# y statistics from DMA-transposed 16-bit planes instead of TensorE transposes, with a new order of projections and a ring for x1

### What is the reference?

```python
h = layernorm(x) * (1 + ca) + sa
q, v = h @ Wq.T, h @ Wv.T                  # 16 heads of 16
state = scan(state * decay + v)            # along the 1024 tokens of a batch
y = layernorm(q * state) * ln_gamma + ln_beta
x = x + ga * ((y * silu(h @ Wg.T)) @ Wo.T)
h = layernorm(x) * (1 + cb) + sb
d = square(relu(h @ W_fc.T)) @ W_proj.T    # 256 -> 1024 -> 256
x = x + gb * spikes(d) / 5                 # five threshold steps on d
```

### What was edited?

- For 13 tiles (2 to 14) y is no longer turned on TensorE. ScalarE splits y into its two 16-bit halves (planes), with the tokens reordered; SyncE stores the planes in memory and a transposing DMA brings them back as tokens in SBUF. VectorE takes the statistics of y there.
- TensorE's order in a slot: queries directly behind values, then the output projection, then hidden chunks 2 and 3. PSUM buffers change owner: values, output sums and x1 tokens use `pair[0]`, queries and gates `pair[1]`. The output projection so waits for both halves of the scan.
- VectorE's order: the scan, z's low part and q times state come ahead of spike passes 3 and 4; the low part of m comes ahead of normalising y; statistics of x come ahead of those of y.
- The last spike pass writes its count over `drive` in PSUM, and the final residual reads it there and writes over x1, which is now a ring of 4 tiles; `result` is gone.
- No engine loop: all slots are written out.

```diff
+            def planes_to_memory(t):
+                n = t - FIRST["y"]
+                wait(sp, y_tok_in, 16 * n)
+                sp.wait_ge(planes_ready, H * n + H)
+                sp.dma_start(y_planes.rearrange("(k p j) t -> p k (j t)", k=H, j=2),
+                             planes.rearrange("p h j t -> p h (j t)")).then_inc(planes_out, 16)
+            def planes_to_tokens(t):
+                n = t - FIRST["y"]
+                wait(sp, stats_ready["y"], t)
+                sp.wait_ge(planes_out, 16 * n + 16)
+                sp.dma_start_transpose(y_tok.rearrange("p c d -> p c d").bitcast(U16), y_planes)\
+                    .then_inc(y_tok_in, 16)
...
+            def y_to_planes(s):
+                n = s + A - FIRST["y"]
+                wait(act, planes_out, 16 * n)
+                wait(act, y_ready, s + A + 1)
+                for j in range(2):
+                    nc.scalar.activation(
+                        planes[:, :, j, :].rearrange("q h (c p) -> q h c p", c=C),
+                        y[:, :, :].bitcast(U16).rearrange("q h (p c j) -> q j h c p", c=C, j=2)[:, j, :, :, :],
+                        ACT.Copy).then_inc(planes_ready, 1)
...
# vector, slot
                 if live(s, E):
+                    spike_pass(s, 1)
+                if live(s, B) and not last_z:
                     gated(s)
...
                 if live(s, E):
-                    spike_pass(s, 1)
                     spike_pass(s, 2)
+                if live(s, A) and not starts(s):
+                    scan(s, p, [0])
                 if live(s, B) and not last_z:
                     z_low(s)
+                if live(s, A) and not starts(s):
+                    scan(s, p, [1])
...
+                if live(s, A):
+                    wait(dve, z_lo_ready, s + B + 1)
+                    q_times_state(s, p)
                 if live(s, E):
                     spike_pass(s, 3)
+                if live(s, B):
+                    attn_residual(s, p)
+                if live(s, E):
                     spike_pass(s, 4)
-                if live(s, A) and not starts(s):
-                    scan(s, p)
-                if live(s, E):
                     last_residual(s, p)
...
                     normalise("m", s, p)
+                if live(s, B):
+                    m_low(s, p)
                 if live(s, A) and not goes_back("y", s):
                     normalise("y", s, p)
-                if live(s, B):
-                    m_low(s, p)
...
# tensor, slot
                 if live(s, A) and not starts(s):
+                    wait(pe, stats_ready["m"], s + B)
                     values(s, p)
-                if live(s, 0):
-                    hidden(s, p, 2)
-                    hidden(s, p, 3)
+                    wait(pe, gate_ready, s + A)
+                    queries(s, p)
                 if live(s, B):
+                    if live(s, A):
+                        wait(pe, scanned, H * (s + A + 1))
...
                     attn_out(s, p)
...
+                    hidden(s, q, 2)
+                    hidden(s, q, 3)
...
                     gates(s, p)
...
-                if live(s, A):
-                    wait(pe, stats_ready["m"], s + B + 1)
+                if live(s, A) and goes_back("y", s):
+                    pe.wait_ge(stats_ready["m"], s + B + 1)
                     y_to_tokens(s)
...
# last residual
-                    last = nc.vector.scalar_tensor_tensor(result[:, q, k, :], spikes[:, k, :],
-                                                          at(GAIN_B, k, s, p, E), x1[:, q, k, :],
+                    last = nc.vector.scalar_tensor_tensor(x1[:, r, k, :], half(drive, k),
+                                                          at(GAIN_B, k, s, p, E), x1[:, r, k, :],
                                                           ALU.mult, ALU.add)
```

More of the change, by code:

```diff
@@ L33 @@
 F32R = mybir.dt.float32r
+U16 = mybir.dt.uint16
 ALU = mybir.AluOpType
@@ L144, in adaln_block @@
         settled = sb("settled", [P, 1])
+        y_tok = by_token[:, 0, :, :]
+        planes = by_token[:, 1, :, :].rearrange("p c d -> p (c d)").bitcast(U16)\
+            .rearrange("p (h j t) -> p h j t", h=H, j=2)
         raw_qvg = state[:, :, :, :].rearrange("p a h t -> p (a h t)")[:, 0:H * 3 * D]
         raw_wo = spikes[:, :, :].rearrange("p h t -> p (h t)")[:, 0:H * D]
-        raw_fc = x1[:, :, :, :].rearrange("p a h t -> p (a h t)")[:, 0:H * HID]
-        raw_proj = result[:, :, :, :].rearrange("p a h t -> p (a h t)")[:, 0:F * D]
+        raw_fc = x1[:, 0:2, :, :].rearrange("p a h t -> p (a h t)")[:, 0:H * HID]
+        raw_proj = x1[:, 2:4, :, :].rearrange("p a h t -> p (a h t)")[:, 0:F * D]
         raw_mod = hidden_f32[:, :, :].rearrange("p r t -> p (r t)").rearrange("p (k n) -> p k n", k=H)
@@ L200, in live @@
             return not isinstance(s, int) or 0 <= s + stage < NT
-        LOOP = (1, (NT - S) // 2)
         def slots(engine, slot):
[L206 to L212, removed]
+            for s in range(0, NT - E):
+                slot(s, s % RING)
         FIRST = {"x": 2, "y": 2, "m": 1}
@@ L221, in at, with before @@
             return mod[:, j * H + k, bass.ds(b, 1)]
-        VV, WO, QQ, TC, GG, TA = (pair[i % 2] for i in range(6))
+        VV = pair[0]
         BACK = {("x", 0): (1, pair[1]), ("x", 1): (2, pair[1]), ("y", 0): (3, pair[1]), ("m", 0): (4, pair[1]),
-                ("y", 1): (5, drive), ("y", NT - 1): (6, pair[0]), ("m", NT - 1): (7, pair[0])}
+                ("y", 1): (5, drive), ("y", NT - 1): (6, pair[1]), ("m", NT - 1): (7, pair[1])}
+        def before(s):
+            return isinstance(s, int) and s < 0
         def goes_back(k, s):
@@ L242, in q_sums, with g_sums, o_sums, x1_tokens @@
         def q_sums(s):
-            return fc_ps if isinstance(s, int) and s < 0 else QQ
+            return fc_ps if before(s) else pair[0] if starts(s) else pair[1]
+        def g_sums(s):
+            return drive if before(s) else pair[1]
+        def o_sums(s):
+            return pair[1] if before(s) else pair[0]
+        def x1_tokens(s):
+            return pair[1] if before(s) else pair[0]
         def y_tokens(s):
-            return drive if isinstance(s, int) and s == -1 else TA
+            return pair[1] if isinstance(s, int) and s == -2 else drive if before(s) else pair[0]
         mod_sums = [pair[0], drive, fc_ps]
-        def g_sums(s):
-            return drive if isinstance(s, int) and s < 0 else GG
         def half(ap, k):
             return ap[:, k * T:(k + 1) * T]
+        y_planes = nc.dram_tensor("y_planes", [2 * D, T], U16, kind="Internal").ap()
         stat_rows = {k: nc.dram_tensor(f"stat_rows_{k}", [2, T], F32, kind="Internal").ap() for k in "xym"}
@@ L283, in statistics_in, with store @@
                 sp.dma_start(rows[k][:, :, :], stat_rows[k].partition_broadcast(P)).then_inc(rows_in[k], 16)
+            def planes_to_memory(t):
[10 more added lines that the diff above has]
+                    .then_inc(y_tok_in, 16)
+            def store(t, r):
+                q = r % 2
+                if isinstance(t, int) and t == NT - 1:
+                    for k in range(H):
+                        sp.wait_ge(result_ready, t + 1 + k)
+                        sp.dma_start(channels(out_ch, t)[:, k, :], x1[:, r, k, :]).then_inc(stored[q], 16)
+                else:
+                    wait(sp, result_ready, t + 1)
+                    sp.dma_start(channels(out_ch, t), x1[:, r, :, :]).then_inc(stored[q], 16)
             def load_modulation(i):
@@ L328, in slot @@
                     statistics_in("x", s + X)
-                if live(s, E):
[L330 to L337, removed]
+                if live(s, A) and not goes_back("y", s):
+                    planes_to_memory(s + A)
+                    planes_to_tokens(s + A)
                 if live(s, B) and not goes_back("m", s):
                     statistics_out("m", s + B)
+                if live(s, E):
+                    store(s + E, (p + E) % RING)
+                if live(s, B) and not goes_back("m", s):
                     statistics_in("m", s + B)
@@ L378, in slot @@
                 if live(s, 0):
-                    for k in range(5):
+                    for k in range(4):
                         low(s, k)
@@ L382, in slot @@
                     inverse_std("m", s + B)
+                if live(s, 0):
+                    low(s, 4)
                 if live(s, A):
@@ L391, in slot @@
                         low(s, k)
+                if live(s, S):
+                    inverse_std("x", s + S)
             def weight_low(hi_count, raw, hi, lo):
@@ L517, in slot @@
                     z_high(s)
-                if starts(s):
+                if live(s, 0):
                     hidden_relu(s, 0)
+                    hidden_square(s, 0)
+                if live(s, B) and not last_z:
                     z_high(s)
[L521 to L525, removed]
-                    if live(s, 0):
[L527 to L531, removed]
```

(92 more changed lines are left out.)

47 lines of the change are left out of this document (19 added, 28 removed).

### What does the profiler show before the change?

How to read it: one execution, slowest core, us unless ns; L and a number is a source line. 1 busy time by engine, 2 the same in 40 slices (tenths; PEclk the granted TensorE clock), 3 DMA queues, 4 the chain that set the end, 5 groups by cost and what they waited for, 6 DMA issues and landing times.

```text
span 610.9 us, 8167 instructions
## 1 busy us (share of the span) xinstructions
PE 590.7 (97%) x2664; PEld 479.8 (79%) x2664; DVE 504.8 (83%) x872; ACT 370.5 (61%) x546; POOL 263.9 (43%) x235
## 2 busy tenths in 40 slices
PE   4979999999999999999999999999999999999995
PEld 4856878888888888888888888888888887888873
DVE  4888789798988979888797989889798886948397
ACT  3433775765747576574757657475765747657570
POOL 1453644534444453443445344444534443443460
PEclk9999999999999999999999999999999999999998
DMA  9322151332516124250522325052242403010000
GB/s 348 135 104 104 35 174 69 74 135 71 173 35 163 78 71 135 69 172 35 155 86 69 137 69 172 35 143 98 71 136 69 139 35 104 35 36 22 13 35 34
DMA packets 27828, 59.16 MB, mean 97 GB/s; under 512 B 13216, under 2 KB 13216, under 8 KB 27552
## 3 DMA queue, kind: packets, MB, share of 16 engines
q1 hardware_dynamic: 27520, 58.11, 29.7%
q10 hardware_dynamic: 288, 0.79, 0.3%
HBM read 50.34 MB, written 8.56 MB: 96 GB/s over the span
## 4 chain that ended last, share of the span: by engine, by line
PE 84%; DVE 6%; DMA 3%; POOL 1%; issue 1%; ACT 0%; SPq 0%
PE fc_ps L939 28%; PE drive L981 26%; PE pair L939 25%; PE pair L946 4%; DMA rows_y<-stat_rows_y 2%; DMA stat_rows_y<-moments_y 1%; DVE by_token L685 1%; DVE state L704 1%; DMA stat_rows_m<-moments_m 1%; DVE stats_y L639 0%; DVE spikes L784 0%; DVE stats_m L639 0%; DVE y L660 0%; DVE y L667 0%; DVE m_lo L741 0%
## 5 line engine op out<-in xcount | busy, mean ns | idle before, releaser
L374 POOL TENSOR_TENSOR sq_lo<-hidden_f,sq_hi 128x512 fp32r<-128x512 f32 x126 | 174.1, 1388 | 191.8 <-ACT sq_hi L445 189.7
L435 ACT ACTIVATE hidden_f<-fc_ps 128x512 f32<-128x512 f32 x128 | 76.1, 595 | 77.1 <-PE fc_ps L939 76.9
L981 PE MATMUL drive<-sq_hi,proj_hi 128*128 128x512 f32 x256 | 103.1, 403 | 0.1
L939 PE MATMUL fc_ps<-m_hi,fc_hi 128*128 128x512 f32 x256 | 102.8, 402 | 0.0
L981 PE MATMUL drive<-sq_lo,proj_hi 128*128 128x512 f32 x256 | 101.5, 396 | 0.0
L939 PE MATMUL fc_ps<-m_hi,fc_lo 128*128 128x512 f32 x256 | 101.5, 396 | 0.0
L981 PE MATMUL drive<-sq_hi,proj_lo 128*128 128x512 f32 x256 | 101.4, 396 | 0.0
L445 ACT ACTIVATE sq_hi<-hidden_f 128x512 fp32r<-128x512 f32 x128 | 80.8, 633 | 6.0 <-DVE hidden_f L765 2.2
L441 ACT ACTIVATE hidden_f<-hidden_f 128x512 f32<-128x512 f32 x124 | 78.3, 633 | 6.2
L939 PE MATMUL fc_ps<-m_lo,fc_hi 128*128 128x512 f32 x256 | 81.0, 398 | 0.9 <-DVE m_lo L741 0.9
L696 DVE SCALAR_TENSOR_TENSOR spikes<-drive,spikes 128x1024 f32<-128x1024 f32 x60 | 73.2, 1220 | 1.1
(11 more groups left out here) (117 smaller groups left out, 981.4 us busy)
## 6 DMA issues: line engine op xcount, KB each, us to landing
xt<-x_tok SPq DMA_DIRECT2D x16, 512.0 KB, 5.7
xc<-x_ch SPq DMA_DIRECT2D x16, 512.0 KB, 7.0
out_ch<-result SPq DMA_DIRECT2D x15, 512.0 KB, 2.7
h<-x_ch SPq DMA_DIRECT2D x14, 512.0 KB, 6.3
rows_x<-stat_rows_x SPq DMA_DIRECT2D x14, 512.0 KB, 4.8
rows_m<-stat_rows_m SPq DMA_DIRECT2D x14, 512.0 KB, 4.0
rows_y<-stat_rows_y SPq DMA_DIRECT2D x13, 512.0 KB, 4.2
hidden_f<-w_mod SPq DMA_DIRECT2D x3, 512.0 KB, 6.4
```

The source lines that it names most:

```text
L374: nc.gpsimd.tensor_tensor(sq_lo[:, k, :], sq[:, k % SQ, :], sq_hi[:, k, :].bitcast(F32), ALU.subtract).then_inc(sq_lo_ready, 1)
L435: nc.scalar.activation(relu[:, k % RELU, :], half(fc_ps, k % 2), ACT.Relu).then_inc(relu_ready, 1)
L939: last = nc.tensor.matmul(out, w[:, columns:columns + P], x, start=i == 0, stop=i == n - 1)
L981: last = nc.tensor.matmul(half(drive, j), w[:, k, j * P:(j + 1) * P], x[:, k, :], start=k == 0 and i == 0, stop=k == F - 1 and i == 2)
```

### How long did it take before?

| | |
|---|---|
| median of 3 runs | 612.72 us (611.8 to 612.97) |
| profiled execution | 612.71 us, span 610.9 us |
| TensorE (PE) busy | 590.7 us, 97% |
| VectorE (DVE) busy | 504.8 us, 83% |
| ScalarE (ACT) busy | 370.5 us, 61% |
| GpSimd (POOL) busy | 263.9 us, 43% |
| granted TensorE clock | 0.996 |

### What was expected?

TensorE was taken to bound the kernel at 35.65 us a slot; a ring of 4.5 + 12.1 + 19.2 us plus handing over, about 35.9 us, adds 13 x 0.25 = 3 us: 615.5 us predicted, range 604 to 624 us.

### Did it help?

Run time went up by 7.5%.

The changed kernel takes 658.27 us (657.21 to 659.5, 4 runs) against 612.42 us before: the ratio is 1.0752, with a 95% interval of 1.0731 to 1.0773. It is 45.9 us slower. The span of the profiled execution is 655.4 us, with a granted TensorE clock of 0.972 on average.

A forecast was written before the change was run, and what follows sets the result against it.

The forecast's parts named there:

- The gain of 12.4 us: TensorE: removing the 8 transposes of y, 0.95 us a slot, is worth 12.4 us in 13 slots, giving 600.4 us.
- the output projection would stand and wait for the scans: TensorE at the output projection, 8.4 us into the slot, needs both scan halves and stands about 1.2 us per slot.
- that piece: VectorE from m's low part through normalising y, five passes and the scans: together 12.1 us.
- the ring closed the way the prediction had drawn it: Slot loop: m's high part 4.5 us after hidden chunk 7, VectorE 12.1, TensorE 19.2, about 35.9 us with handing over.
- the rest of the ring: TensorE from output projection to end of chunk 7, 19.2 us, then 4.5 us until m's high part is made.
- the 0.1 us that had been allowed for handing over: Between the pieces of the slot's ring: 0.1 to 0.2 us of handing over.
- The planes' passes: ScalarE's two extra passes lie beside the ring.
- the 9 us that the prediction assumed: Planes' way through memory: storing and transposing together some 9 us, leaving about 2 us to spare; slower transfers would hold VectorE.
- The way to the other side: VectorE reaches the scans a microsecond earlier than summed, the wait shrinks to 0.3 us, 604 us; chance of faster 0.32.

### Why was the prediction wrong?

The prediction was 615.5 us, 3 us slower than before, with a range of 604 to 624 us. Measured were 658.3 us, 45.9 us slower. The direction was right and the size wrong by a factor of about 15.

**The main cause.** The new order of work costs the time, and the way of the planes adds to it. The order makes the output projection wait for both halves of the scan, and VectorE does them behind the low part of m, the normalising of y and three spike passes; the next low part of m in turn hangs on work that TensorE, ScalarE and GpSimd do only behind that output projection. This ring takes 38 to 39.5 us a slot (from one low part of m to the next), against 35.65 us of TensorE's work before. The proof is one move: with spike passes 1 and 2 put behind the scans and all else of the change kept, planes too, the kernel took 622.1 us instead of 658.3 us. With the planes taken out and the order kept it still took 644.8 us, 31.4 us above the kernel before; the other 14.5 us come with the planes in that order. With the planes put into the old order the kernel took 741.4 us (a single run). In both of these orders the planes cost time; only with the two spike passes behind the scans they gain it.

**What held.** The gain of 12.4 us from the 8 transposes of 0.95 us in 13 slots is near what the runs show: with the two passes behind the scans, 622.1 us with planes stood against 633.8 us with the transposes. The agreement is no proof of the sizing, as another chain holds each of the two kernels. That the output projection would stand and wait for the scans, behind VectorE's low part of m, y, passes and scans, was also right: 12.1 us were summed for that piece, and the trace has 12.45 us (325.63 to 338.08 us). Two of its terms were off against each other: normalising y took 2.4 instead of 2.8 us, and z's low part 1.8 instead of 1.2 us. And with the planes taken out the ring closed the way the prediction had drawn it, through TensorE to hidden chunk 7 and from there to m's high part, 37.4 us in most slots.

**The step that failed: the rest of the ring.** The prediction closed it through TensorE alone: 19.2 us from the output projection to the end of hidden chunk 7, and 4.5 us from there to the end of m's high part, 23.7 us. The trace of the changed kernel has 26.6 us for this (299.01 to 325.6 us), in two parts:

- From the output projection to chunk 7 it took 20.8 us (to 319.8 us), 1.6 us more. The wait ahead of it was 2.9 us, and behind that wait the granted clock was 0.53 for 3 us, so the output projection took 4.34 us, where 2.81 us had been reckoned and 3.08 us were measured behind shorter waits at the full clock. The prediction had priced the wait at its own length only. In a slot with a wait of 1.67 us the clock stayed at 1.00. The Trainium skill ("TensorE: Matmul & The Clock Gate", Part 1) describes a gate that lets TensorE's clock fall to 1.2 GHz when the engine has been idle. The trace agrees: the clock fell behind nine of the ten waits of 2.8 to 3.1 us, and behind none of 1.7 to 1.8 us.
- From chunk 7 to m's high part it took 5.8 us, 1.3 us more. m's high part wasn't held by the hidden chunks but by the rows of m, which landed at 318.9 us, and by VectorE's four operations on them, 4.7 us instead of 2.5 us. This way to m, over hidden chunk 2 on ScalarE and GpSimd, the inverse deviation of m behind it and two transfers (1.57 and 4.85 us), had never been followed in the prediction. In the kernel before it had slack: there VectorE waited 1.8 us in all for these rows. The shift of the output projection used that slack up.

With the 0.35 us of the first piece, less the 0.1 us that had been allowed for handing over, these make the 39.0 us of that slot, where 35.9 us had been forecast. The 12 slots from tile 1 to tile 13 took 38.8 us on average, 2.9 us over the forecast each, 34.5 us together. Another 7.8 us are lost against the kernel before ahead of these slots and behind them; in the first slot TensorE waits 3.6 us for y ahead of the output projection, a wait that the change put there. Together that is 42.3 of the 42.8 us by which the forecast was missed.

**Longer operations on VectorE.** Subtracting and scaling m runs beside GpSimd's subtractions in the changed kernel and takes 1.1 us on average for each operation, where it took 0.7 to 0.8 us before. Single ones take up to 1.85 us. The Trainium skill ("SBUF — State Buffer", SBUF: two separate sides) says that a VectorE operation with two SBUF inputs and a GpSimd operation that reads SBUF take turns at a shared port, the loser waiting for the other's whole instruction. The trace agrees: an operation of 0.68 us that began at 319.56 us, while a subtraction of GpSimd ran until 320.80 us, took 1.78 us. The last residual agrees too. With both tensors in SBUF it took 0.72 to 1.79 us in the kernel before; with its count in PSUM each of the 30 took 0.74 or 0.75 us. No run here moved GpSimd's work away, so the share of this in the 46 us isn't isolated.

**The planes' passes.** The prediction called them beside the ring. That held only in part. With one plane split instead of two, which takes 2.05 us of work off ScalarE in each of 12 slots, the kernel was no faster (669.0 us), but its clock was lower too. In three of the changed kernel's 12 slots, those in which the clock stayed up, the chain does go through the plane passes. And with the output projection put behind hidden chunks 2 and 3, which shortened TensorE's branch, the kernel took 644.6 us and not under 628 us, because the chain then went from y over 4 us of plane passes to ScalarE's hidden chunks and GpSimd's subtractions, with the deviation of m behind them. Storing took 2.8 us and transposing 4.3 us, within the 9 us that the prediction assumed without a row for it; VectorE didn't wait for the transposing DMA.

**The way to the other side.** The 604 us named as the strongest way needed the wait to shrink to 0.3 us. With the two spike passes behind the scans the wait did shrink to 0.3 us a slot, and the kernel took 622 us: the ring through the statistics and rows of m, with waits of 0.44 us for x1 on TensorE, held a slot at 35.9 us, where 34.7 us of work and 0.3 us of wait had been reckoned. So that branch too had left the statistics of m out.

### What carries over to other kernels?

When an operation is taken off the bounding engine and the order is changed for it, follow every chain that leaves a newly waited-for result and comes back a slot later, with transfers and small engines in it, and compare each sum with the slot; slack in the old trace need not be left in the new one. Of two orders on a helper engine, the one that puts the result for the bounding engine first can be worth more than the operation saved: here two passes of 1.2 us moved by a few places were worth 37 us over the kernel. A wait on TensorE of some 3 us should be priced with the products behind it at the lower clock, too: here that was 1.3 to 1.5 us on top of 2.9 us of waiting.

### What did the runs show of the hardware?

- Behind nine of the changed kernel's ten waits of 2.8 to 3.1 us at the output projection TensorE ran at the lower clock for a while (0.53 on average over the 3 us behind one of them), and 12 products took 4.3 to 4.6 us; behind waits of 1.5 and 1.67 us the clock stayed at 1.00, and they took 3.1 us. Twice it stayed up behind a long wait as well: behind 2.87 us in the changed kernel and behind 2.96 us in the one without planes.
- The splitting pass on ScalarE, 1024 elements of 16 bits read 16 bytes apart in each partition, took 2.07 us, twice the 1.03 us of a pass over 1024 contiguous 32-bit elements. The Trainium skill ("SBUF — State Buffer", Door 1: The DMA port swizzle) speaks of 16-byte lines in SBUF, with a penalty for each access that goes to a new line. Every read here goes to a new line, and the doubled time agrees; no run changed the distance of the reads alone.
- The transposing DMA of 512 KB into 128 partitions landed 4.3 us after its issue, the plain store of the same data after 2.8 us; with the planes in the old order the transposing DMA took 6.1 us. The two DMAs in the changed kernel, with median us to landing:

```profile
y_planes<-by_token SPq DMA_DIRECT2D x13, 512.0 KB, 2.8
...
by_token<-y_planes SPq DMA_TRANSPOSE x13, 4.3
```

- The final residual with its count in PSUM takes 1.41 us for both halves. With both tensors in SBUF it took 2.43 us in a slot of the kernel before, 0.73 us for the first half and 1.79 us for the second. The microsecond saved lies behind the scans in VectorE's order and not ahead of them.
